# Causal attention in a transformer layer: scores of the next tile between parts of the weighted sum

**Profiler page.** One profiled execution on the slowest core, in us unless ns is written; L12 is line 12 of the kernel. 1 busy time (PEld: TensorE's weight loads), 2 busy tenths in 40 slices (PEclk: granted clock), 3 DMA queues, 4 the chain that ended last, 5 costly groups with the idle time before them and its releaser, 6 DMA issues.

```text
span 3526.0 us, 42096 instructions; the slowest of 8 cores (3509.0 to 3526.0 us)
## 1 busy us (share of the span) xinstructions
PE 3409.1 (97%) x17184; PEld 1603.2 (45%) x17184; DVE 1410.9 (40%) x1341; ACT 517.0 (15%) x779; POOL 113.2 (3%) x217
## 2 busy tenths in 40 slices
PE   6989999999999999999999999999989999889997
PEld 5654444444444444444444444444434444334443
DVE  2233235535777677767777776110101101210112
ACT  2332221111111111111111111100000000100001
POOL 2000000000000000000000000000000000000000
PEclk9999999999999999999999999999999999989999
DMA  9411246433444544455545553472252225842235
GB/s 159 83 43 43 55 120 199 164 127 78 126 126 126 126 126 126 126 127 129 132 129 132 131 131 99 93 206 55 47 185 79 77 72 174 281 137 77 72 120 179
DMA packets 158508, 424.46 MB, mean 120 GB/s; under 512 B 8432, under 2 KB 82288, under 8 KB 141680
## 3 DMA queue, kind: packets, MB, share of 16 engines
q1 hardware_dynamic: 125456, 276.97, 23.6%
q0 software_dynamic: 30560, 128.01, 19.8%
q10 hardware_dynamic: 2304, 16.78, 1.4%
HBM read 407.12 MB, written 109.05 MB: 146 GB/s over the span
## 4 chain that ended last, share of the span: by engine, by line
PE 93%; DMA 3%; ACT 1%; DVE 1%; issue 1%; another core or an unknown queue 1%; SPq 0%; POOL 0%; ACTq 0%; DVEq 0%; POOLq 0%
PE up L389 25%; PE up L398 25%; PE dps L422 24%; PE av L310 6%; PE av L326 3%; PE sc L326 3%; PE pja L260 2%; PE tps L371 2%; DMA w2h<-w2p 1%; PE tr L240 1%; PE sc L279 1%; DMA V<-xo 1%; PE pjs L263 1%; DVE Praw L472 0%
## 5 line engine op out<-in xcount | busy, mean ns | idle before, releaser
L422 PE MATMUL dps<-w2h,hgrp 128*128 128x512 bf16 x4096 | 891.6, 381 | 37.1 <-DMA w2h<-w2p 37.1
L389 PE MATMUL up<-y1t,w1b 128*128 128x512 bf16 x4096 | 925.8, 379 | 1.5 <-ACT y1t L695 1.5
L398 PE MATMUL up<-y1t,w3b 128*128 128x512 bf16 x4096 | 925.8, 379 | 0.0
L422 PEld LDWEIGHTS dps<-w2h,hgrp 128*128 128x128 bf16 x4096 | 402.3, 98 | 526.3 <-issue 47.8
L389 PEld LDWEIGHTS up<-y1t,w1b 128*128 128x128 bf16 x4096 | 400.7, 98 | 484.6 <-issue 1.8
L398 PEld LDWEIGHTS up<-y1t,w3b 128*128 128x128 bf16 x4096 | 400.8, 98 | 483.3
L595 DVE TENSOR_TENSOR hst<-silu,up 128x512 bf16<-128x512 bf16 x256 | 176.2, 688 | 799.5 <-PE up L398 796.6
L610 DVE TENSOR_TENSOR z<-dps,z 128x512 f32<-128x512 f32 x64 | 44.3, 691 | 816.7 <-PE dps L422 816.7
L736 ACT ACTIVATE silu<-up 128x512 bf16<-128x512 f32 x256 | 152.9, 597 | 1126.5 <-PE up L389 1126.5
L310 PE MATMUL av<-V,PT 128*128 128x512 bf16 x1088 | 243.7, 384 | 12.4 <-ACT ob L687 12.3
L581 DVE TENSOR_TENSOR ty<-tx 128x2048 f32<-128x2048 f32 x96 | 219.3, 2285 | 0.0
(11 more groups left out here) (81 smaller groups left out, 1298.5 us busy)
## 6 DMA issues: line engine op xcount, KB each, us to landing
w2h<-w2p SPq DMA_DIRECT2D x72, 1024.0 KB, 5.2
tx<-w2c SPq DMA_DIRECT2D x32, 2048.0 KB, 13.5
w1b<-w1tp POOLq DMA_DIRECT2D x64, 512.0 KB, 5.7
w3b<-w3tp POOLq DMA_DIRECT2D x64, 512.0 KB, 7.2
hid<-hst SPq DMA_DIRECT2D x64, 512.0 KB, 7.6
w2p<-tw SPq DMA_DIRECT2D x32, 1024.0 KB, 14.1
hgrp<-hid SPq DMA_DIRECT2D x32, 1024.0 KB, 12.0
V<-xo POOLq DMA_DIRECT2D x32, 512.0 KB, 60.4
```

Source lines behind the costliest of these rows:

```text
L389: mm = t.matmul(up[n % 2][:], w1b[hc % 3][:, k * 128:(k + 1) * 128], y1t[:, k, n * 512:(n + 1) * 512], start=(k == 0), stop=(k == 15), ski ...
L398: mm = t.matmul(up[2 + n % 2][:], w3b[hc % 3][:, k * 128:(k + 1) * 128], y1t[:, k, n * 512:(n + 1) * 512], start=(k == 0), stop=(k == 15), ...
L422: mm = t.matmul(dps[m][:], hgrp[2 * qb + h2 // 4][:, h2 % 4, m * 128:(m + 1) * 128], w2h[s % 3][:, :, h2, :], start=(qb == 0 and h2 == 0), ...
```

**Timings so far.**

| | before |
|---|---|
| time, median of 3 runs | 3525.39 us (3522.77 to 3665.96) |
| profiled execution, its own time | 3527.58 us |
| span of the slowest core (0) in the profile | 3526.0 us |
| spans of the 8 cores | 3509.0 to 3526.0 us |
| TensorE (PE) busy | 3409.1 us (97%) |
| VectorE (DVE) busy | 1410.9 us (40%) |
| ScalarE (ACT) busy | 517.0 us (15%) |
| chain that ended last | PE 93%, DMA 3%, ACT 1%, DVE 1%, issue 1% |

**Task.**

```python
state  = x @ Ws                          # rank 256
action = x @ Wa
q = state @ action.T / 16                # causal mask
w = softmax(q)
y = layernorm(x + (w @ x) @ Wo.T + bo)
h = fwht(silu(y @ W1.T) * (y @ W3.T))    # 8192 wide
out = layernorm(y + h @ W2.T)
```

**Patch.** Score blocks of tile q+1 are placed after groups of eight matmuls in parts 0 and 1 of tile q's sum (part 0 alone for tile 7). Only the first two groups of a tile's exponentials are transposed ahead of its sum; the others, and the transposes of the last tile's output, follow groups of part 0. VectorE takes a maximum per score block into `pm` and then one over these. ScalarE takes the exponential of tile q+1 after the sum's second copy (after the first for tile 7). At the start, the first projection runs ahead of the transposes of the second rows, and `wa` is loaded in two halves with a semaphore each.

```diff
+NG = [-(-c // 8) for c in NCK]
+def blocks_after(q, n, g):
+    if q == 15:
+        return range(0)
+    passes = 1 if q == 7 else 2
+    each = -(-NBK[q + 1] // (passes * NG[q]))
+    at = (n * NG[q] + g) * each
+    return range(min(at, NBK[q + 1]), min(at + each, NBK[q + 1]))
+
+def outs_after(q, g):
+    if NG[q] == 1:
+        return range(2)
+    return [h for h in range(2) if g == NG[q] - 2 + h]
...
 # TensorE
             def project(i):
                 for h in range(4):
-                    if i < 15:
+                    if 0 < i < 15:
                         x_transposes(i + 1, h)
...
+                if i == 0:
+                    for h in range(4):
+                        x_transposes(1, h)
...
             def weighted_sum(q):
                 for n in range(4):
                     if 4 * q + n >= 2:
                         t.wait_ge(av_a, 4 * q + n - 1)
-                    for c in range(NCK[q]):
-                        if n == 0 and c % 8 == 0:
-                            evicted(t, TR_T[q] + c // 8)
-                        mm = t.matmul(av[n % 2][:], PT[:, PT0[q] + c, :], V[c][:, n * 512:(n + 1) * 512],
-                                      start=(c == 0), stop=(c == NCK[q] - 1), skip_group_check=True)
-                    mm.then_inc(av_mm, 1)
+                    for g in range(NG[q]):
+                        if n == 0:
+                            evicted(t, TR_T[q] + g)
+                        for c in range(8 * g, min(8 * g + 8, NCK[q])):
+                            mm = t.matmul(av[n % 2][:], PT[:, PT0[q] + c, :], V[c][:, n * 512:(n + 1) * 512],
+                                          start=(c == 0), stop=(c == NCK[q] - 1), skip_group_check=True)
+                        if g == NG[q] - 1:
+                            mm.then_inc(av_mm, 1)
+                        if n == 0 and g + 2 < NG[q]:
+                            p_transposes(q, g + 2)
+                        if n == 0 and q > 0:
+                            for h in outs_after(q, g):
+                                out_transposes(q - 1, h)
+                        for b in blocks_after(q, n, g):
+                            score_block(q + 1, b)
...
-            scores(0)
+            score_block(0, 0)
             for q in range(16):
                 if q < 7:
                     project(2 * q + 2)
                     project(2 * q + 3)
-                p_transposes(q)
-                if q < 15:
-                    scores(q + 1)
-                if q > 0:
-                    out_transposes(q - 1)
+                for g in range(min(2, NG[q])):
+                    p_transposes(q, g)
                 weighted_sum(q)
...
 # VectorE, in score_copy(q, b), after the copy of block b
-                v.wait_ge(sc_v, SC_AT[q + 1])
-                v.reduce_max(sm[:, NMAX, q % 2:q % 2 + 1], Praw[:, 0:WID[q]], axis=AX.X,
-                             negate=True).then_inc(nmax_v, 1)
+                v.wait_ge(sc_v, u + 1)
+                if b > 0:
+                    v.wait_ge(pm_v, u)
+                v.reduce_max(pm[:, b:b + 1], Praw[:, o:o + wd], axis=AX.X).then_inc(pm_v, 1)
+                if b == NBK[q] - 1:
+                    v.wait_ge(pm_v, u + 1)
+                    v.reduce_max(sm[:, NMAX, q % 2:q % 2 + 1], pm[:, 0:NBK[q]], axis=AX.X,
+                                 negate=True).then_inc(nmax_v, 1)
...
 # ScalarE, in attend(q), after the copies of the transposes
                     a.activation(ob[:, n * 512:(n + 1) * 512], av[n % 2][:], AF.Copy,
                                  scale=sm[:, INV, q % 2:q % 2 + 1]).then_inc(av_a, 1)
+                    if q < 15 and n == (0 if q == 7 else 1):
+                        softmax(q + 1)
...
 # GpSimd (loads)
-            g.dma_start(out=wa_bf[:], in_=d_wa).then_inc(l_wa, 16)
+            for i in range(2):
+                g.dma_start(out=wa_bf[:, 8 * i:8 * i + 8, :], in_=d_wa[:, 8 * i:8 * i + 8, :]).then_inc(l_wa[i], 16)
             g.dma_start(out=ws_bf[:], in_=d_ws).then_inc(l_ws, 16)
```

More of the change, by code:

```diff
@@ L129, in build_nc @@
         bns = at("bns", [128, 8, 4, 6], F32, CONST + 2848)
+        pm = at("pm", [128, 8], F32, CONST + 2848)
         lnb = at("lnb", [128, 9, 8], F32, CONST + 3616)
@@ L190, in build_nc @@
         l_x = [sem(f"l_x{c}") for c in range(32)]
-        l_wa, l_ws = sem("l_wa"), sem("l_ws")
+        l_wa, l_ws = [sem(f"l_wa{i}") for i in range(2)], sem("l_ws")
         tr_mm, tr_v, tr_a = sem("tr_mm"), sem("tr_v"), sem("tr_a")
@@ L194, in build_nc @@
         sc_mm, sc_v = sem("sc_mm"), sem("sc_v")
+        pm_v = sem("pm_v")
         nmax_v, exp_a, inv_v = sem("nmax_v"), sem("exp_a"), sem("inv_v")
@@ L250, in project @@
                         evicted(t, TR_X[i] + 3)
[L251 to L254, removed]
+                        if i > 0:
                             t.wait_ge(ac_v, i)
                             t.wait_ge(st_a, i)
+                    if i == 0 and h == 2:
+                        t.wait_ge(l_ws, 16)
                     m = h % 2
                     for k in range(16):
+                        if i == 0 and h == 0 and k % 8 == 0:
+                            t.wait_ge(l_wa[k // 8], 16)
                         if h < 2:
@@ new lines, in score_block @@
+            def score_block(q, b):
+                j, u = ORD[q], SC_AT[q] + b
+                wd = min(512, WID[q] - 512 * b)
+                if b == 0:
+                    t.wait_ge(ac_v, j + 1)
+                    t.wait_ge(st_a, j + 1)
+                if u >= 2:
+                    t.wait_ge(sc_v, u - 1)
+                for r in range(2):
+                    mm = t.matmul(sc[u % 2][:, 0:wd], st_bf[r][:, j * 128:(j + 1) * 128],
+                                  ac_bf[r][:, 512 * b:512 * b + wd],
+                                  start=(r == 0), stop=(r == 1), skip_group_check=True)
+                mm.then_inc(sc_mm, 1)
@@ new lines, in p_transposes, with out_transposes @@
+            def p_transposes(q, g):
+                u = TR_T[q] + g
+                if g == 0:
+                    t.wait_ge(exp_a, q + 1)
+                bank_free(u)
+                for c in range(8 * g, min(8 * g + 8, NCK[q])):
+                    mm = t.transpose(tr[u % 2][:, c - 8 * g, :], Pb[:, c * 128:(c + 1) * 128], ident_bf[:])
+                mm.then_inc(tr_mm, 1)
+            def out_transposes(q, h):
+                u = TR_O[q] + h
+                if h == 0:
+                    t.wait_ge(av_a, 4 * q + 4)
+                bank_free(u)
+                for k in range(8):
+                    mm = t.transpose(tr[u % 2][:, k, :], ob[:, (8 * h + k) * 128:(8 * h + k + 1) * 128],
+                                     ident_bf[:])
+                mm.then_inc(tr_mm, 1)
@@ L352, in _ @@
                     project(2 * q + 3)
-                p_transposes(q)
-                if q < 15:
-                    scores(q + 1)
-                if q > 0:
-                    out_transposes(q - 1)
+                for g in range(min(2, NG[q])):
+                    p_transposes(q, g)
                 weighted_sum(q)
             out_project(0)
-            out_transposes(15)
+            out_transposes(15, 0)
+            out_transposes(15, 1)
             for r in range(1, 16):
@@ L443, in x_evict, with ac_evict @@
                                   tr[0][:]).then_inc(tr_v, 1)
+            def ac_evict(i):
+                v.wait_ge(pj_mm, 2 * i + 1)
+                v.tensor_copy(ac_bf[0][:, i * 256:(i + 1) * 256], pja[:, 0, :])
+                v.tensor_copy(ac_bf[1][:, i * 256:(i + 1) * 256], pja[:, 1, :]).then_inc(ac_v, 1)
             def project(i):
+                if i == 0:
+                    ac_evict(0)
                 for h in range(4):
@@ L477, in p_evict, with score_copy @@
-            def p_evict(q):
+                    if h == 2 and i > 0:
+                        ac_evict(i)
+            def score_copy(q, b):
+                u = SC_AT[q] + b
+                wd = min(512, WID[q] - 512 * b)
+                p, o = sc[u % 2], 512 * b
+                if b == 0:
+                    if q > 0:
+                        v.wait_ge(exp_a, q)
+                    if q == 0:
+                        v.wait_ge(l_mask, 16)
+                    if q == 8:
+                        v.wait_ge(pj_mm, 32)
+                v.wait_ge(sc_mm, u + 1)
+                if b == NBK[q] - 1:
+                    if wd == 512:
+                        v.tensor_copy(Praw[:, o:o + 256], p[:, 0:256])
+                    v.tensor_tensor(Praw[:, WID[q] - 256:WID[q]], p[:, wd - 256:wd], mask_sb[:],
+                                    ALU.add).then_inc(sc_v, 1)
+                else:
+                    v.tensor_copy(Praw[:, o:o + 512], p[:]).then_inc(sc_v, 1)
+                v.wait_ge(sc_v, u + 1)
+                if b > 0:
+                    v.wait_ge(pm_v, u)
+                v.reduce_max(pm[:, b:b + 1], Praw[:, o:o + wd], axis=AX.X).then_inc(pm_v, 1)
+                if b == NBK[q] - 1:
```

(80 more changed lines are left out.)

**Predicted.** TensorE was taken to bound the attention stage, with idle time to be won: 22 us removed less 16 us back gave 6 us, plus 4 us at the start made 10 us, for 3515 us, range 3502 to 3525.

**After the run.** The kernel now needs 0.74% less time.

| | before | after |
|---|---|---|
| time, median of 5 runs each | 3522.77 us | 3498.43 us |
| ratio, 95% interval | | 0.9926 (0.9906 to 0.9945) |
| span of the slowest core in the profile | 3526.0 us (core 0) | 3495.0 us (core 5) |
| spans of the 8 cores | 3509.0 to 3526.0 us | 3485.0 to 3495.0 us |
| first scores begin, 8 cores | 44.5 to 46.6 us | 43.3 to 46.1 us |

What follows compares the result with a forecast made beforehand.

Steps and rivals of the forecast that it cites:

- the start: TensorE's start: the first projection runs in the gap before the second rows' transposes, forecast to save 4 us.
- The exponential's new place: Attention stage: exponential no longer ahead of the sum's copies, removing 9 of 12.4 us idle before the weighted sum.
- the score waits: Attention stage: 9.6 us idle before the scores, waiting for VectorE's copy of a score block; most forecast to go.
- transposes of the exponentials: Attention stage: 5.5 us idle before them, 4 us forecast removed since later transposes follow eight matmuls.
- what comes back: Attention stage: new waiting of 16 us, set against about 22 us removed.
- the wait for the first transposes: Each tile's sum waits for the copy of its first transposes: 16 tiles at 0.8 us, 13 us.
- the bunched score blocks of tile 7: Tile 7: reductions follow every copy and come in bunches beside a short sum, an estimated 3 us more waiting.
- The step that failed: Attention stage: removed waits sized from TensorE's 27.5 us of idle time, about 22 us taken as removed.

**Why the forecast had the direction but less than half of the gain.**

The forecast took 22 us of TensorE's idle time in the attention stage as removed and 16 us as coming back, and gave 4 us to the start: 10 us. The kernel gained 26.

**The main cause.** The exponential's new place on ScalarE is worth about two thirds of the gain. With that alone moved in the kernel before, the time fell by the ratio 0.9952 (0.9936 to 0.9968), 17 of the 26 us (11 to 23 us by the interval). In the kernel before, ScalarE waited for the next tile's maximum and took its exponential ahead of the copies of the sum that were ready, and TensorE, with two banks for the sum, stood for those copies: 12.3 us in all, up to 3.3 us at once in tile 7. With the exponential behind the second copy (the first in tile 7) this is 0.5 us.

**What the forecast left out: the clock.** Four of the eight cores before had stretches at half the granted clock between 60 and 260 us, four of them on the slowest core, as at 0.51 (about 1.2 GHz) from 65.4 to 68.8 us right behind a break of 2.21 us. All eight cores had the same breaks (the four longest were 2.2, 2.2, 2.0 and 3.3 us); why the clock fell on four of them alone stays open. Comparing that core with one without such stretches, the attention stage takes 442.7 against 434.4 us; 1.8 us of the difference is a longer last wait before the output projection, so the clock costs an estimated 6.5 us there. With the exponential moved, no core has such a stretch; with the new start alone, six cores have. So the half-clock stretches came from the breaks that the exponential's old place made. How much of the 6.5 us counts in the total is not shown: the waits for the sum's copies that went with the exponential's move are 12.9 us of the 17 (from start to start, 13.6 to 0.7), which leaves about 4 us, within an interval of nearly 6 us either way. "TensorE: Matmul & The Clock Gate" of the Trainium skill, section "HAM oscillation — how this bites in real kernels", tells of waits for DMA between groups of matmuls, behind which the engine is throttled again. These traces agree that the clock can fall behind a break; here it fell behind breaks of 2.0 to 3.3 us, and they came from ScalarE's order.

**The mis-sized term: the score waits.** The forecast took the idle time in front of the score blocks, 9.6 us, as all that could be won. The idle time is less than these waits cost. In the kernel before, two blocks (four matmuls) come at this pace (timeline of core 0; the last line, from core 5, is a run of 32 matmuls without a wait):

```profile
365.40 1.19 PE L279 MATMUL sc<-ac,st 128*128 128x512 bf16 x4 [0.51 <-DVE Praw L472]
...
366.94 1.19 PE L279 MATMUL sc<-ac,st 128*128 128x512 bf16 x4 [0.35 <-DVE Praw L472]
...
233.32 7.07 PE L310 MATMUL av<-V,PT 128*128 128x512 bf16 x32
```

From start to start are 1.54 us. Matmuls of this shape that wait for nothing follow each other every 0.216 us (the run of 32 took 7.07 us, of which the last one's own 0.379 us), so four need 0.86 us: the loss is 0.68 us where the idle time shows 0.35. A matmul's span of 0.379 us covers 0.16 us in which the next could already have begun, so each break hides that much in busy time (twice here, for the break between the two blocks is too short to show as idle). Adding up what start-to-start times have above the undisturbed pace over the stage, on core 5 of both kernels, where the clock did not fall: score blocks 18.3 us before and 3.7 after, waits for the sum's copies 13.6 and 2.3, transposes of the exponentials 7.6 and 0.1, the sum's waits for the first transposes 0.3 and 13.5. The forecast had 9.6, 9 and 4 us of removal, with 3 us to come back on the score blocks; the traces have 18.3, 11.3 and 7.5, with 3.7 back. "Trainium Kernel Development and Optimization" of the Trainium skill, section "Performance Expectations", calls matmul busy time a bad metric for how close a kernel is to roofline, because matmuls are pipelined; the trace agrees that it hides time, with these 18.3 us against 10.8 us of idle time before all score blocks.

**Right: what comes back.** The forecast had 16 us, 13 for the wait for the first transposes and 3 for the bunched score blocks of tile 7. The same account gives 13.2 and 3.7 us. So the interleaving of scores and transposes takes away 14.6 + 7.5 = 22.1 us and gives back 13.2, 8.9 us net. No run had it alone; but the attention stage takes 421.5 to 423.9 us on the 8 cores with only the exponential moved and 413.4 to 415.7 in the changed kernel, 8 us less in the median, and the changed kernel's other two parts showed no gain in the ratio when taken apart.

**Wrong: the start.** The forecast gave 4 us to the first projection's new place. The second projection did begin 3.1 us earlier, but at half the granted clock: TensorE stood again and again for rows of x (0.91, 1.88 and 2.28 us), so that the transposes that were put at about 6 us took 7.1 (29.66 to 36.73), and the first 16 matmuls took 3.62 in place of 1.91 us. The kernel before also had 16 matmuls of 3.62 us, in its first projection behind the 13.4 us gap; the new order has them in the second. The first scores began 0.8 us earlier on the slowest cores. Alone, the new start gave the ratio 1.0004 (0.9994 to 1.0014).

**No part in it that the ratio shows: the maxima per block.** The changed kernel with one maximum over the whole row kept the ratio, 0.9926 (0.9907 to 0.9945), an interval of 7 us either way. Parts 2 and 3 of a tile's sum are long enough for maximum and exponential; in tile 7, where they are not, what the one maximum saved on score copies (1.9 us) it lost on the sum's copies (2.1 us). Its attention stage was still 2 us longer in the median (417.0 against 415.0 us): behind its break of 3.26 us in tile 7 the clock fell to half on six of eight cores, where the stage took 415.4 to 418.9 us, and on the other two it took 413.6 and 414.0. So the maxima per block may be worth some 2 us.

**The step that failed** is thus the sizing of the removed waits by the idle column alone, with no price for the clock behind them. The forecast had 22 us removed and 16 back, 6 us net in the attention stage; from start to start 37.1 us were removed (18.3 + 11.3 + 7.5, the score blocks the most mis-sized at 18.3 for 9.6) and 16.9 came back, 20.2 us net, and on the slowest core the clock added an estimated 6.5 us. The exponential's new place was forecast at 9 us and measured 17 when it alone was moved. The mechanism and the direction were right.

**What to carry to other kernels.**

On an engine that works in order, place the long operation for the next tile behind the short copies that another engine waits for: here the exponential's new place was worth 17 us, and all the interleaving on TensorE an estimated 9. Price a wait on a pipelined engine from start to start against the undisturbed pace, not by the idle column, and look at the granted clock right behind each longer break, on every core, when the slowest one sets the time. When work that used to fill a gap moves elsewhere, ask what the gap waits for: the sum's 13.5 us of waiting for its first transposes are the price of this change.

**What the runs showed of the hardware.**

- Breaks of 2.0 to 3.3 us in TensorE's work were followed by a stretch at a granted clock of 0.50 or 0.51 on some cores and not on others of the same run, though all had the same breaks: four of eight before, six of eight with the new start alone, and none with the exponential moved, where the break in tile 0 had shrunk from 2.21 to 0.50 us. With one maximum per row, a break of 3.26 us in tile 7 was followed by it on six cores; one of 1.24 us in the changed kernel was followed by it on none.
- At the start of the changed kernel, breaks of 1.88 and 2.28 us with little work between them were followed by a granted clock of 0.50 from 34.6 to 41.4 us. The second projection began 3.1 us earlier there, and 16 of its matmuls took 3.62 us in place of 1.91.
- VectorE's maximum over 512 columns took 0.69 us, 64 of them 43.9 us, without an effect that the ratio shows: they lengthened the waits for score copies by 1.9 us and shortened those for the sum's copies by 2.1 us.
